# Self-attention of a perceiver layer: steps of one head group each, against steps taken two at a time

**Profiler page.** How to read it: one execution, slowest core, us unless ns; L and a number is a source line. 1 busy time by engine, 2 the same in 40 slices (tenths; PEclk the granted TensorE clock), 3 DMA queues, 4 the chain that set the end, 5 groups by cost and what they waited for, 6 DMA issues and landing times. The chain is left out here.

```text
span 1076.6 us, 26841 instructions
## 1 busy us (share of the span) xinstructions
PE 1008.7 (94%) x9513; PEld 861.0 (80%) x9513; DVE 854.0 (79%) x2176; ACT 593.3 (55%) x1605; POOL 598.9 (56%) x857
## 2 busy tenths in 40 slices
PE   5998999999999999999667899999999998999998
PEld 4776777877777778777446788988888987899998
DVE  6777788888888888888766888888888898667673
ACT  3436666766666667766553466566565666322221
POOL 1237677767676677767634755555465557222221
PEclk9999999999999999999989999999999999999999
DMA  9412122121112122121413000000000000000000
GB/s 345 143 52 82 48 60 63 46 62 49 61 48 63 49 63 60 48 63 48 140 47 158 1 2 2 2 1 2 2 2 2 2 2 2 2 12 20 10 19 20
DMA packets 28512, 51.19 MB, mean 48 GB/s; under 512 B 3432, under 2 KB 17384, under 8 KB 26728
## 3 DMA queue, kind: packets, MB, share of 16 engines
q1 hardware_dynamic: 28392, 49.61, 14.7%
HBM read 46.45 MB, written 3.15 MB: 46 GB/s over the span
## 5 line engine op out<-in xcount | busy, mean ns | idle before, releaser
L999 PE MATMUL ps<-rounded 128*128 128x256 f32 x1376 | 405.8, 295 | 4.4 <-ACT words L958 3.0
L1001 PE MATMUL ps<-rounded 128*128 128x256 f32 x1376 | 390.8, 284 | 0.0
L1000 PE MATMUL ps<-rounded 128*128 128x256 f32 x1376 | 390.3, 284 | 0.0
L999 PEld LDWEIGHTS ps<-rounded 128*128 128x128 f32 x1376 | 259.7, 189 | 19.6 <-issue 16.2
L1000 PEld LDWEIGHTS ps<-rounded 128*128 128x128 f32 x1376 | 260.3, 189 | 1.4
L1001 PEld LDWEIGHTS ps<-rounded 128*128 128x128 f32 x1376 | 260.0, 189 | 1.4
L623 POOL TENSOR_TENSOR words<-words 128x256 f32<-128x256 f32 (+1 forms) x128 | 128.3, 1003 | 155.5 <-DVE words L1491 154.3
L808 ACT ACTIVATE words<-words 128x256 f32<-128x256 f32 x256 | 116.0, 506 | 41.8 <-DVE words L1453 41.0
L795 ACT ACTIVATE words<-ps,words 128x257 f32<-128x257 f32 x256 | 119.6, 476 | 18.8 <-DVE words L1447 13.2
L1487 DVE TENSOR_TENSOR words<-ps,words 128x256 f32<-128x256 f32 x192 | 80.5, 419 | 33.0 <-PE ps L1001 31.1
L1447 DVE TENSOR_REDUCE words<-ps 128x2 f32<-128x514 f32 x128 | 82.0, 681 | 27.5 <-PE ps L1078 27.5
(11 more groups left out here) (124 smaller groups left out, 1901.9 us busy)
## 6 DMA issues: line engine op xcount, KB each, us to landing
words<-in_kvT SPq DMA_DIRECT2D x64, 257.0 KB, 2.6
words<-in_pairs SPq DMA_DIRECT2D x8, 1024.0 KB, 7.1
words<-in_kvn SPq DMA_DIRECT2D x64, 128.0 KB, 2.4
words<-in_x SPq DMA_DIRECT2D x2, 1024.0 KB, 10.4
words<-in_qS SPq DMA_DIRECT2D x1, 2048.0 KB, 7.9
words<-in_gu SPq DMA_DIRECT2D x2, 1024.0 KB, 9.0
words<-in_oS SPq DMA_DIRECT2D x1, 2048.0 KB, 7.8
out<-words SPq DMA_DIRECT2D x8, 256.0 KB, 2.1
```

Source lines behind the costliest of these rows:

```text
L999: nc.tensor.matmul(o, wh, xh, start=first and j == 0, stop=False)
L1000: nc.tensor.matmul(o, wh, xl, start=False, stop=False)
L1001: ins = nc.tensor.matmul(o, wl, xh, start=False, stop=last and j == n - 1)
```

**Old kernel.**

| what | value |
|---|---|
| time, median of 3 runs | 1083.15 us (1080.33 to 1084.32) |
| the profiled execution's own time | 1078.38 us |
| its span in the profile | 1076.6 us |
| mean granted TensorE clock | 0.991 of full speed |
| TensorE matmul busy | 1008.7 us (94%) |
| VectorE busy | 854.0 us (79%) |
| ScalarE busy | 593.3 us (55%) |
| GpSimd busy | 598.9 us (56%) |

**Reference program.**

```python
q = (hidden_states @ q_w.T).reshape(b, s, NH, HD).transpose(0, 2, 1, 3)
k_r = hidden_states @ kr_w.T
...
q = q * cos + _rotate_half(q) * sin
k = k * cos + _rotate_half(k) * sin
...
scores = jnp.einsum('bhqd,bhkd->bhqk', q, kf) / jnp.sqrt(jnp.asarray(HD, dt))
scores = jnp.where(causal, scores, jnp.finfo(dt).min)
attn = jax.nn.softmax(scores, axis=-1)
out = jnp.einsum('bhqk,bhkd->bhqd', attn, v)
out = out.transpose(0, 2, 1, 3).reshape(b, s, NH * HD)
return out @ o_w.T
```

**Change tried.** Odd steps return at once, and an even step does the work of two. On TensorE the order is now both projections, the output product of the first item six back, both transposes, the output product of the second item, the scores of both items, the values of both items, and in two of four pairs the product for `v`. The values move from five steps back to four. The scores fill a whole PSUM bank for two items, and the transposed weights share the two banks of the values. The mask, the maximum, the sum, the reciprocal, the subtraction, the exponential and the normalization each handle two items (512 elements for each partition) in one instruction. VectorE's order is now low parts of the context, sum and reciprocal, residual, both rotary multiplications, then mask and maximum. The residual of both halves of the previous tile is added at r = 6, where it was added at r = 5 and r = 6. Two more places move with it: the conversions of later weights and the last layer norm, spread over steps before.

The core of the diff (buffers, then GpSimd, ScalarE, TensorE and VectorE; the old lines of the engines are in the listing above):

```diff
@@ -200,9 +200,9 @@
-        smax = carve(2, 8)
-        ssum = carve(2, 8)
-        srcp = carve(2, 8)
+        smax = carve(16)
+        ssum = carve(16)
+        srcp = carve(16)
...
-        SCS = ps[:, 2, 0:2 * P]
+        SCS = ps[:, 2, :]
         QS = [ps[:, 0:2, :].rearrange("p a b -> p (a b)")[:, 0:CH * FT], ps[:, 3, :]]
-        TRS = ps[:, 2, 2 * P:4 * P]
-        AVS = ps[:, 4:6, 0:2 * P]
-        AVP = AVS.rearrange("p h (k t) -> p h k t", k=4)
+        TRS = [ps[:, 4 + i, 0:2 * P] for i in range(2)]
+        AVS = [ps[:, 4:6, i * 2 * P:(i + 1) * 2 * P] for i in range(2)]
+        AVP = [x.rearrange("p h (k t) -> p h k t", k=4) for x in AVS]
+        def sm_pair(r):
+            return sm[:, r % 4:r % 4 + 2].rearrange("p i (g t) -> p (i g) t", g=8)
...
             def s_step(u, r, cur, prev, par):
                 n = 8 * u + r
+                if r % 2:
+                    return
...
+                if alive(r, 4, cur, prev):
+                    pool.wait_ge(srcp_ready, n - 2)
+                    before = sm_pair(r + 2)
+                    nc.gpsimd.tensor_tensor(before, before, srcp.unsqueeze(2).to_broadcast([P, 16, 32]),
+                                            ALU.mult).then_inc(sweights_ready, 2)
+                if cur:
+                    if r == 0 and not prev:
+                        pool.wait_ge(op_done, NT)
+                    add(0)
+                    add(1)
                 if alive(r, 2, cur, prev):
...
             def s_step(u, r, cur, prev, par):
...
+                if alive(r, 4, cur, prev):
+                    act.wait_ge(strans_done, n - 2)
+                    at_least(act, sav_done, n - 4)
+                    for i in range(2):
                         for k in range(2):
+                            dst = bd[:, i].rearrange("p k (c b s) -> p k c b s", c=2, b=2)[:, :, :, k]
+                            last = nc.scalar.mul(dst, TRS[i].rearrange("p (k c s) -> p k c s", k=4, c=2), EVEN[:, k:k + 1])
                         last.then_inc(bd_act, 1)
+                if cur:
+                    mask_keys(0)
+                if alive(r, 4, cur, prev):
+                    act.wait_ge(sav_done, n - 2)
+                    at_least(act, sproj_done, n - 3)
+                    for i in range(2):
+                        nc.scalar.copy(halves(ctxH[:, i]), AVP[i]).then_inc(sctx_evac, 1)
+                if r in (0, 2) and cur:
+                    act.wait_ge(v_done, 2 * u + r // 2 + 1)
+                    if u > 1:
+                        act.wait_ge(sav_done, 8 * (u - 1))
+                    nc.scalar.copy(v[par][:, r // 2], VPS).then_inc(v_evac, 1)
                 if alive(r, 2, cur, prev):
+                    act.wait_ge(sshifted, n)
+                    nc.scalar.activation(sm_pair(r), sm_pair(r), ACT.Exp).then_inc(sexp_done, 2)
+                if cur:
+                    mask_keys(1)
...
             def s_step(u, r, cur, prev, par):
...
+                def projection(g):
+                    for c in range(CH - g):
+                        cols = slice(c * P, (c + 1) * P)
+                        last = product(QS[g][:, c * FT:(c + 1) * FT],
+                                       [(WQ[0][:, kc, r + g, cols], WQ[1][:, kc, r + g, cols]) if c < 2
+                                        else (WKS[0][:, kc, w], WKS[1][:, kc, w]) for kc in range(KD)],
+                                       [(hU[par][:, 0, kc], hU[par][:, 1, kc]) for kc in range(KD)])
+                    last.then_inc(sqk_done, 1)
+                def turn():
+                    if alive(r, 4, cur, prev):
+                        pe.wait_ge(sweights_ready, n - 2)
+                        at_least(pe, sctx_lo, n - 4)
+                        for i in range(2):
+                            for e in range(2):
+                                last = nc.tensor.transpose(TRS[i][:, e * P:(e + 1) * P],
+                                                           sm[:, (r + 2 + i) % 4, e * P:(e + 1) * P], ident)
+                            last.then_inc(strans_done, 1)
                 if cur:
                     if r == 0:
                         pe.wait_ge(u_lo, u + 1)
                         if not prev:
                             pe.wait_ge(w_lo, 3)
+                    elif not prev:
                         pe.wait_ge(w_lo, w + 3)
                     at_least(pe, srope_mul, n - 1)
+                    projection(0)
+                    at_least(pe, srope_mul, n)
+                    if r == 0 and not prev:
                         pe.wait_ge(cx_evac, XP * NT)
                         pe.wait_ge(ae_ready, NT)
+                    if r in (2, 4):
+                        pe.wait_ge(v_evac, 2 * u + r // 2)
+                    projection(1)
+                if cur and not prev and r == 4:
+                    ln_transposes(2 * NT, 0, 7)
+                if alive(r, 6, cur, prev):
+                    wm, _ = item(r, 6)
+                    pe.wait_ge(sctx_lo, n - 4)
                     if wm == 0:
+                        pe.wait_ge(sresid_done, 2 * u + 1)
                         if not prev:
                             pe.wait_ge(lnT_evac, 2 * NT)
                     if not prev:
                         pe.wait_ge(wo_lo, wm + 1)
+                    for a in range(2):
+                        if a:
+                            turn()
+                        last = product(OPS[a], [(ctxH[:, a, pr], ctxL[a][:, pr]) for pr in range(4)],
+                                       [(WOH[0][:, 4 * wm + pr], WOH[1][:, 4 * wm + pr]) for pr in range(4)],
+                                       first=wm == 0, last=wm == 3)
+                        last.then_inc(sproj_done, 1)
+                else:
+                    turn()
+                if not cur and r == 0:
+                    pe.wait_ge(srope_mul, 8 * NF)
+                    for k in range(2):
+                        ln_transposes(2 * NT + 1 + k, k, k)
+                if alive(r, 2, cur, prev):
+                    wm, _ = item(r, 2)
+                    pe.wait_ge(keys_masked, 8 * u + r)
+                    pe.wait_ge(srope_added, n)
+                    at_least(pe, smasked, n - 2)
+                    for a in range(2):
+                        for b in range(BT):
+                            for k in range(2):
+                                o = SCS[64 * k:64 * k + 64, a * 2 * P:(a + 1) * 2 * P].rearrange(
+                                    "p (e b t) -> p e b t", e=2, b=BT)[:, :, b]
+                                qv = rq[:, wm % 2, k, a * FT + b * 64:a * FT + (b + 1) * 64]
+                                kv = kz[:, wm % 2, k, a].rearrange("p (e b t) -> p e b t", e=2, b=BT)[:, :, b]
+                                last = nc.tensor.matmul(o, qv, kv, start=True, stop=True)
+                        last.then_inc(sscore_done, 1)
+                if alive(r, 4, cur, prev):
+                    wm, _ = item(r, 4)
+                    at_least(pe, sctx_lo, n - 4)
+                    mine = v[par if r >= 4 else 1 - par]
+                    if wm == 0:
+                        pe.wait_ge(v_evac, 2 * u + 2)
+                    pe.wait_ge(bd_act, n - 2)
+                    for a in range(2):
+                        for k in range(2):
+                            for e in range(2):
+                                for h in range(2):
+                                    rows = slice(64 * h, 64 * h + 64)
+                                    last = nc.tensor.matmul(AVS[a][64 * e:64 * e + 64, h, k * P:(k + 1) * P],
+                                                            mine[rows, a, (2 * wm + k) * 64:(2 * wm + k + 1) * 64],
+                                                            bd[rows, a, 2 * e + k], start=True, stop=True)
+                        last.then_inc(sav_done, 1)
+                if r in (0, 2) and cur:
+                    pe.wait_ge(srope_mul, n + 2)
+                    rows = slice(r // 2 * P, r // 2 * P + P)
+                    product(VPS, [(hU[par][:, 0, kc, rows], hU[par][:, 1, kc, rows]) for kc in range(KD)],
+                            [(WVS[0][:, kc], WVS[1][:, kc]) for kc in range(KD)]).then_inc(v_done, 1)
...
             def s_step(u, r, cur, prev, par):
...
+                def rope(g):
+                    nq = (CH - g) * FT
+                    full = [P, CH - g, 2, P]
+                    half = [64, CH - g, 2, P]
+                    q = QS[g][:, 0:nq].rearrange("p (c a t) -> p c a t", a=2, t=P)
+                    x1, x2 = (x[g].rearrange("p (c a t) -> p c a t", a=2, t=P) for x in (r1, r2))
+                    cos, sin = (x[:, 0:nq // 2].rearrange("p (c t) -> p c t", t=P).unsqueeze(2) for x in (SCOS, SSIN))
+                    dve.wait_ge(sqk_done, n + g + 1)
+                    at_least(dve, srope_added, n + g - 1)
+                    nc.vector.tensor_tensor(x1, q, cos.to_broadcast(full), ALU.mult)
+                    norm()
```

(149 more changed lines are left out.)

103 lines of the change are left out of this document (11 added, 92 removed).

**Predicted.** The prediction took TensorE to bound the self-attention: 8 tiles at -0.5 to -1 us give -4 to -8 us, the drain adds some 2, leaving about -5 us, 1078 us, with 1066 to 1092 as the range.

**After the run.** Slower: a run takes 1.8% more time than it did.

| | before | changed |
|---|---|---|
| median | 1082.43 us (4 runs) | 1101.85 us (4 runs, 1100.76 to 1103.65) |
| ratio | 1 | 1.0182 (95% interval 1.0157 to 1.0207) |
| span of the profiled execution | 1076.6 us | 1100.8 us |
| mean granted TensorE clock | 0.991 | 0.966 |
| TensorE, VectorE, ScalarE, GpSimd busy | 1008.7, 854.0, 593.3, 598.9 us | 1014.8, 839.3, 587.7, 589.2 us |

What follows compares the result with a forecast made beforehand.

Steps and rivals of the forecast that it cites:

- TensorE bounds the stage: In the self-attention TensorE is the bound, busy for 59.63 us of 60 between 720 and 780 us; VectorE has 51.85.
- fewer changes of kind: On TensorE a pair enters scores and values once instead of twice: 0.1 to 0.3 us less, 0.4 to 1.2 a tile.
- About 1 us a tile of TensorE's waits: In the self-attention, perhaps 1 us a tile of TensorE's present waits goes away with the looser order.
- The relay fits: Between values and output product evacuation and subtractions fit; sum and normalization, twice 0.62 us on GpSimd, just fit before the transposes.
- The two residuals of a tile: At r = 6 both lie ahead of the output product, which waits for them: 1 us in each tile.
- 8 tiles at a gain of 0.5 to 1 us: Over the self-attention's tiles, the sum of the terms: -4 to -8 us in all.
- the drain's 2 us: At the end of the attention the last pairs drain through wider instructions, some 2 us more.
- The way to the other side: Relay from values to transposes outlasts TensorE's 9.5 us: 0.5 us more a pair, 1093 us; slower by over 0.5% had 0.23.

**Why the prediction was wrong.**

The forecast was 1078 us, most likely somewhat faster; measured were 1101.85 us, 1.8% slower (1.6 to 2.1%).

**The main cause.** The change does two steps (a pair) at a time. That gained 12.2 us over the six middle tiles, but lost 3.4 us in the first tile, 9.7 us in the last and 17.3 us in the drain (the last pairs, with no projection left to fill TensorE): 30.4 us. The net loss of 18.2 us is nearly all of the 19.4 us between the medians. More than half of the 30.4 us is queue order, with the lower clock that came with the waits. Jobs of other stages stood at the end of a step, where a step was short; at the end of a pair they stand in front of the relay (maximum, exponential, sum, normalization, transposes, values, low part), for which TensorE waits. In the drain VectorE made the low part of the context, ready at 934.09 us, only at 940.66 us, behind the first feed-forward step. In the first tile TensorE waited 3.7 us for the rotary products, because the product for `v` had moved one pair forward. Moving just these jobs (the low part of the feed-forward weights, the first product for `v`, the first feed-forward steps and the last tokens' low part) took the ratio from 1.0182 to 0.9994 (0.9972 to 1.0016), with the pairs kept, and in the trace the three stretches from 30.4 to 11.9 us: 5.6 us in the first tile (2.2 more than it had lost), 6.9 in the last and 6.0 in the drain. The same jobs were not reordered in the kernel before, so this shows what held the pairs back, and not that pairs are as good as single steps at their best.

Of the 11.9 us left, 11.3 are in the drain. TensorE is idle there for 6.0 us where it was idle for 1.4, above all in waits of 2.5 us a pair for the evacuation and low part of two items. The granted clock is 0.82 where it was 1.00: about 11 of the 29.9 us are at the lower level, 1.2 GHz, where 12 products take 2.9 us and not 1.4 to 1.5, so by my estimate some 5 us are the clock's. Making the last scores earlier changed nothing clear of noise (0.9987, 0.9966 to 1.0008), so what would shorten this drain was not shown.

**TensorE bounds the stage, and fewer changes of kind save time.** The prediction said so and put it at 0.1 to 0.3 us a pair. The mechanism was right and the term too small: one pair spends 2.47 us on transposes, scores and values where two steps spent 3.04, so 0.57 us, and the tile's period went from 42.2 to 40.2 us. In the profiles of the changed kernel and of its six variants with jobs reordered the middle is 12.2 or 12.3 us shorter.

**About 1 us a tile of TensorE's waits goes away.** This term had no room: in the six middle tiles TensorE was idle for 2.6 us in all before and for 4.2 us after.

**The relay fits between the output product and the transposes.** Right in the steady state. The two residuals of a tile were to cost 1 us of waiting in every tile; TensorE waited for them four times and 2.4 us in all between 680 and 860 us, 0.6 us each.

**The sum counted 8 tiles at a gain of 0.5 to 1 us, with 2 us for the drain.** This is the step that failed. Only the six middle tiles run at the steady period, and the drain's 2 us were put down to wider instructions alone, without following each engine's order through the last tile: the ends cost 27.0 us (9.7 + 17.3), and the first tile's 3.4 us stood nowhere. The order could be read from the code. In the kernel before, ScalarE casts the feed-forward weights in an even step and GpSimd subtracts them in the odd step that follows. In the changed kernel both stand at the end of the same pair, so the subtraction waits for the cast, right ahead of the next pair's normalization. In the trace that held ready weights back by 3.2 to 3.6 us a pair, and TensorE waited 10.9 us for them. With this subtraction moved alone the kernel took 1094.73 us (ratio 1.0127 in place of 1.0182), and the last tile's excess fell from 9.7 to 2.8 us.

**The way to the other side** was a relay longer than TensorE's work in every pair, 1093 us. The side was right and the place wrong: the middle tiles never showed it; only tiles with foreign jobs and pairs without projection did.

**What stays open.** Some 5.6 us of the 24.2 us between the two profiled spans lie ahead of the attention's first projection, where the code is the same. It is no waiting: up to there TensorE is idle for 39.5 us in the changed kernel and was for 46.7 us before, but it is busy for 539.8 us and was for 527.2, at a granted clock of 0.96 and 0.99 (0.66 and 1.00 in the 20 us from 560). The seven profiles of paired kernels are 2.7 to 10.1 us longer there. The kernel before has one profile only, and it is of one of its fastest executions: its others went up to 1085.86 us, at a mean clock of 0.974. So whether the change brings the lower clock ahead of the attention, or that one execution happened to be good, was not settled. Nor was the drain split by cause: moving the first feed-forward steps one pair later changed no time (1.0182), and only in the traces did it take 2 us off.

**What to carry to other kernels.**

Merging two steps moves everything at a step's end to a pair's end: list the jobs that ride along (loads' conversions, the next stage's first steps, residuals) and ask of each what it waits for and what ready work stands behind it on the same engine. Price the first round, the last round and the drain each on its own; a gain per round counts only for rounds that run at the steady period. The Trainium skill (Perfetto Trace Analysis, section Optimizing Scalar/DVE Operations) has the other half of it: where these engines are not saturated but cause bubbles elsewhere, breaking instructions up may let work be completed sooner. The traces fit it: in the drain TensorE waited 1.4 us in all with single items, and with pairs and every foreign job moved away 6.0 us. No run here split only the drain again, so it stays untested.

**What the runs showed of the hardware.**

Waiting cost TensorE twice. In the drain of the changed kernel it stood idle for 3.7 us before 936.61 us and for 3.5 us before 941.99 us. The granted clock from there to 944.92 us was 0.50, the lower level of 1.2 GHz, and 12 rounded products, up to the start of the transposes behind them, took 2.9 us, where the same takes 1.4 to 1.5 us in this kernel's middle tiles at the upper level, 2.4 GHz. Between 940 and 960 us the granted clock was 0.71.

All six reordered kernels left the middle tiles the same to 0.1 us, at a granted clock of 1.00, while the stretch ahead of them, the same code in each, varied by 7.4 us (2.7 to 10.1) between profiles: differences of a few us between single profiles mean nothing until one knows in which stretch they lie, and at which clock it ran.
